# Summing four routed result rows per token block by one reduction over the row index into PSUM, in a Mamba + mixture-of-experts layer

## What was changed

Before, the four rows (k = 0..3) of both blocks of a pair are halved by one SBUF addition of 1024 elements a partition, halved again by one of 512, and added to `res` by a third of 512. After, each block has one `tensor_reduce` over k, which reads 1024 elements a partition and writes 256 to PSUM bank 3, and one addition of 512 elements adds both blocks' sums from PSUM to `res`. The first block's reduction stands where the first halving stood; the second's stands in the same iteration, behind `act_low`. The `y_pair` buffer is free again once both reductions are done (`pair_used` counts 2 a pair), where before it was free after the addition to `res` in the SUM_QUADS iteration.

```diff
+        SUM_BANK = 3
@@ load_pair
-                at_least(sp_, f"pair_used{i % 2}", i // 2)
+                at_least(sp_, f"pair_used{i % 2}", 2 * (i // 2))
@@ VectorE
-            def pair_half(i):
-                y = y_pair[i % 2]
+            summed = psum[:, SUM_BANK, :].rearrange("p (b d) -> p b d", d=D)
+
+            def sum_results(i, blocks):
+
                 at_least(dve, f"pair_in{i % 2}", 32 * (i // 2 + 1))
-                V.tensor_tensor(y[:, :, 0:2, :], y[:, :, 0:2, :], y[:, :, 2:4, :], ALU.add).then_inc(s["pair_halved"], 1)
+                V.tensor_reduce(summed[:, blocks, :], y_pair[i % 2][:, blocks, :, :].rearrange("p b k d -> p b d k"),
+                                axis=AX_X, op=ALU.add).then_inc(s[f"pair_used{i % 2}"], 1)
 
             def sum_pair(i):
-                y, x2 = y_pair[i % 2], res[:, 2 * i:2 * i + 2, :]
-                at_least(dve, "pair_halved", i + 1)
-                V.tensor_tensor(y[:, :, 0, :], y[:, :, 0, :], y[:, :, 1, :], ALU.add).then_inc(s["pair_added"], 1)
+                x2 = res[:, 2 * i:2 * i + 2, :]
+                at_least_alone(dve, f"pair_used{i % 2}", 2 * (i // 2 + 1))
+                V.tensor_tensor(x2, x2, summed[:, :, :], ALU.add).then_inc(s["pair_added"], 1)
                 at_least(dve, "pair_added", i + 1)
-                V.tensor_tensor(x2, x2, y[:, :, 0, :], ALU.add).then_inc(s[f"pair_used{i % 2}"], 1)
-                at_least_alone(dve, f"pair_used{i % 2}", i // 2 + 1)
                 for b in range(2 * i, 2 * i + 2):
                     V.bn_stats(o_stats[:, b, :], res[:, b, :]).then_inc(s["o_bn"], 1)
@@ iteration
                 if q in HALF_QUADS:
-                    pair_half(HALF_QUADS.index(q))
+                    sum_results(HALF_QUADS.index(q), slice(0, 1))
                 late_first(q)
...
                 act_low(j, u)
...
+                if q in HALF_QUADS:
+                    sum_results(HALF_QUADS.index(q), slice(1, 2))
                 late_last(q)
                 if q == SENT + 1:
                     pick(SENT)
                 if q in SUM_QUADS:
                     sum_pair(SUM_QUADS.index(q))
```

More of the change, by code:

```diff
@@ L231, in mamba_moe @@
             y_in0 y_in1 y_in2 y_in3 y_in4 y_in5 y_in6 y_in7 y_in8 y_in9 y_in10 y_in11 y_in12 y_in13 y_in14 y_in15
-            pair_in0 pair_in1 pair_halved pair_added pair_used0 pair_used1 y_paired y_total
+            pair_in0 pair_in1 pair_added pair_used0 pair_used1 y_paired y_total
             cut_done
@@ L401, in mamba_moe @@
         SPARE_BANK = 6
+        SUM_BANK = 3
+        assert all(a < b for a, b in zip(SUM_QUADS[:-1], HALF_QUADS[1:])) and LATE_TABLE + 1 < HALF_QUADS[0]
         def dt_bank(t, c):
@@ L2283, in _ @@
             for i in range(len(SUM_QUADS), BLOCK_PAIRS):
-                pair_half(i)
+                sum_results(i, slice(0, 1))
+                sum_results(i, slice(1, 2))
                 sum_pair(i)
```

## What the kernel has to compute

```python
# first: x = layernorm(x + (mamba(x) + x))
topk_w = topk_w / (topk_w.sum(-1, keepdims=True) + 1e-20) * SCALE
cw = (one_hot(topk_idx, E) * topk_w[..., None]).sum(1)
act = silu(einsum('nh,eih->nei', xf, Wg)) * einsum('nh,eih->nei', xf, Wu)
y = einsum('nei,ne,ehi->nh', act, cw, Wd)
shared = silu(xf @ Ws_g.T) * (xf @ Ws_u.T) @ Ws_d.T
ffn = x + (y + shared)
x = layernorm(x + ffn)
```

## Where the time went without the edit

| what | value |
|---|---|
| time, median of 3 (range) | 547.38 us (547.13 to 548.02) |
| the profiled execution, time / span | 546.79 us / 545.1 us |
| TensorE (matmul) busy, share of the span | 516.5 us, 95% |
| VectorE busy | 415.2 us, 76% |
| ScalarE busy | 376.9 us, 69% |
| GpSimd busy | 326.3 us, 60% |
| mean granted TensorE clock | 0.994 |
| stretch 435 to 458 us: TensorE / VectorE busy of 23.00 us | 23.00 / 18.96 us |
| stretch 503 to 514 us: TensorE / VectorE busy of 11.00 us | 9.98 / 10.41 us |
| stretch 514 to 530 us: TensorE / VectorE busy of 16.00 us | 16.00 / 13.76 us |
| share of time the DMA engines are busy, 458 to 481 us | 0.95 |

### Profiler output for the unedited kernel

One profiled execution on the slowest core, in us unless ns is written; L12 is line 12 of the kernel. 1 busy time (PEld: TensorE's weight loads), 2 busy tenths in 40 slices (PEclk: granted clock), 3 DMA queues, 4 the chain that ended last, 5 costly groups with the idle time before them and its releaser, 6 DMA issues.

```text
span 545.1 us, 11730 instructions
## 1 busy us (share of the span) xinstructions
PE 516.5 (95%) x3157; PEld 443.6 (81%) x3157; DVE 415.2 (76%) x1111; ACT 376.9 (69%) x961; POOL 326.3 (60%) x361
## 2 busy tenths in 40 slices
PE   5898899999999999999998999999999999999994
PEld 4687586686877868778676889999999999999893
DVE  4888598897997979989797847535444379879985
ACT  4694867948668486683745557778777787777753
POOL 3412013128657476576877777777777777777710
PEclk9999999999999999999999999999999999999998
DMA  7995403224233342312399867986666899997996
GB/s 165 289 267 180 164 38 118 78 83 142 77 132 110 121 143 72 138 68 102 109 290 401 267 221 252 303 272 206 202 219 190 275 307 336 339 308 271 303 389 204
DMA packets 70151, 111.06 MB, mean 204 GB/s; under 512 B 12260, under 2 KB 53477, under 8 KB 69576
## 3 DMA queue, kind: packets, MB, share of 16 engines
q1 hardware_dynamic: 56856, 74.36, 43.7%
q0 software_dynamic: 12672, 35.67, 17.6%
q10 hardware_dynamic: 560, 0.27, 0.2%
HBM read 61.63 MB, written 49.69 MB: 204 GB/s over the span
## 4 chain that ended last, share of the span: by engine, by line
PE 61%; SPq 12%; DMA 7%; DVE 6%; issue 6%; ACT 6%; POOL 1%; ACTq 0%; POOLq 0%; DVEq 0%
PE psum L792 8%; PE psum L733 5%; PE psum L735 5%; PE psum L734 5%; PE psum L862 4%; PE psum L767 4%; DMA tiles_in<-x_buf 4%; PE psum L986 4%; PE psum L988 4%; PE psum L987 4%; PE psum L970 3%; SPq L461 3%; SPq L557 3%; DMA gu_hi_buf<-w_hi_now 2%; PE psum L1010 2%
## 5 line engine op out<-in xcount | busy, mean ns | idle before, releaser
L665 POOL DMA_INDIRECT x_buf<-row,row_id x128 | 129.1, 1009 | 51.3 <-issue 35.6
L657 POOL TENSOR_TENSOR m<-xc,zs 128x512 f32<-128x512 f32 x32 | 41.4, 1315 | 93.2 <-DVE shift L1530 55.0
L986 PE MATMUL psum<-ew_gu_hi,t_hi 128*128 x286 | 83.6, 292 | 0.4 <-issue 0.4
L988 PE MATMUL psum<-ew_gu_hi,t_lo 128*128 x286 | 80.8, 282 | 0.0
L987 PE MATMUL psum<-ew_gu_lo,t_hi 128*128 x286 | 80.8, 282 | 0.0
L1452 DVE SCALAR_TENSOR_TENSOR xc<-psum,cw_taps,xc 128x511 f32<-128x511 f32 (+2 forms) x96 | 70.7, 738 | 6.3 <-ACT halo_x L1121 4.8
L722 POOL DMA_INDIRECT y_buf<-y_out,y_ids x56 | 57.4, 1026 | 16.9 <-issue 12.7
L792 PE MATMUL psum<-wout,m 128*128 128x256 f32 x256 | 57.3, 382 | 1.1 <-DVE m L1487 0.6
L2058 DVE TENSOR_TENSOR e_act<-g_act,psum 128x512 f32<-128x512 f32 x36 | 24.6, 683 | 43.4 <-ACT g_act L1290 41.2
L792 PEld LDWEIGHTS psum<-wout,m 128*128 128x128 f32 x256 | 48.0, 190 | 10.0 <-DVE sp L1479 3.1
L733 PE MATMUL psum<-x_hi,win_hi 128*128 128x512 f32 x128 | 53.1, 415 | 2.5 <-issue 1.2
(11 more groups left out here) (256 smaller groups left out, 1397.6 us busy)
## 6 DMA issues: line engine op xcount, KB each, us to landing
tiles_in<-x_buf SPq DMA_DIRECT2D x143, 144.0 KB
y_pair<-y_buf SPq DMA_DIRECT2D x20, 512.0 KB
y_in<-y_buf SPq DMA_DIRECT2D x12, 512.0 KB, 7.8
xT<-in_x_T SPq DMA_DIRECT2D x8, 512.0 KB, 4.2
xtok<-in_x_tok SPq DMA_DIRECT2D x8, 512.0 KB, 3.5
gu_hi_buf<-w_hi_now SPq DMA_DIRECT2D x8, 512.0 KB, 3.8
x_buf<-pad_row SPq DMA_DIRECT2D x17, 144.0 KB
raw_gu<-in_wg_T SPq DMA_DIRECT2D x16, 128.0 KB, 3.2
```

Of the source, the lines that this page charges most:

```text
L665: nc.gpsimd.indirect_dma_start(out=x_buf, out_offset=bass.IndirectOffsetOnAxis(ap=row_id[t % ROWS][:, b, k:k + 1], axis=0), in_=row[t % RO ...
L986: pe.matmul(o, t_hi[par][:, k, r], w_hi, start=k == 0, stop=False)
L988: mm = pe.matmul(o, t_lo[par][:, k, r], w_hi, start=False, stop=k == KD - 1)
```

## Measured

New time over old: 1.0234, so slower.

The changed kernel took 560.33 us (median of 9 runs, 558.78 to 563.68) beside 547.79 us for the kernel before (10 runs): a ratio of 1.0234, 95% interval 1.0208 to 1.0260, so 2.3% slower, or 12.5 us. The time lies outside the predicted range.

What follows compares the result with a forecast made beforehand. TensorE was taken to bound the kernel from iteration 22, VectorE close behind; 0.4 us carried from iteration 33, 0.5 from 34, 1.1 from 35's second reduction and some 0.1 for 33's start, summed as +1.2 us, gave 548.6 us (547.1 to 550.0).

Steps and rivals of the forecast that it cites:

- What bounds the kernel there: From iteration 22 on TensorE is hardly ever idle; VectorE's work counts only where it is later than TensorE needs it.
- The price of the reduction: Each reduction reading 1024 elements was estimated at 1.22 us, so a pair becomes 3.13 us, 0.53 us more.
- How much of it reaches the end: Of 5.3 us more VectorE work over ten pairs, most falls into slack of about 0.7 to 1 us an iteration.
- the forecast of +1.2 us: The sum of the delays predicted for the end of the kernel, mostly from the second reduction of iteration 35.
- only 0.1 us: Term added for the start of iteration 33, some 0.1 us.
- 0.4 us of lag that VectorE carried on: Term for VectorE's delay carried over from iteration 33 into 34 and 35, where it has no idle left: 0.4 us.
- the picks: Behind iteration 35's second reduction they start 2.0 us later; TensorE takes them up 1.1 us later, moving the end as much.
- The early release: Buffer free up to one iteration earlier, SyncE's queue loses a 9.8 us wait; would end at 546.2 us; chance of faster 0.15.

## Afterwards

### Why the prediction was wrong

The change made the kernel 2.3% slower, and the main cause is the order in which the reductions read SBUF. With `p b k d -> p b d k` a reduction of 1024 elements takes one element from each of four rows in turn, 1 KB apart, and it took 2.00 us. With everything else kept and four neighbouring elements added instead (which gives other sums), it took 1.22 us and the kernel 550.25 us beside 547.82 us for the kernel before. So of the 2.3% that the change cost, 0.3% (interval 0.15 to 0.5%) stands with the new operations, places and releases, and the other 2.0% is the order of reading.

- **What bounds the kernel there.** The prediction said that TensorE is hardly idle from iteration 22 on, that VectorE follows close behind, and that VectorE's work counts where it comes late. This held. TensorE's matmuls waited 8.7 us for VectorE's multiplication in the changed kernel between 434 and 520 us, 0.2 us before.
- **The price of the reduction: the step that failed.** It took one reduction of 128 elements (286 ns), which read neighbours, and the slope of additions, which read whole rows, and gave 1.22 us for 1024 elements. That is right for neighbours (1220 ns measured), and wrong by 0.78 us for the rows as this change reads them (2000 ns). None of the rows that it used showed an operation on SBUF in that order, and the prediction carried the price over without asking about the order. A pair (two blocks, so two reductions and an addition) so costs 4.68 us and not 3.13 us, 2.08 us more than before and not 0.53.
- **The Trainium skill, SBUF — State Buffer, the note on SBUF cachelines behind the port table (Door 1: The DMA port swizzle),** says that SBUF has lines of 16 bytes, that at least two hits in a line are needed for full bandwidth, and that an access that crosses to a new line pays. The runs agree on fp32: elements 4 and 8 bytes apart took 1.22 us a reduction, 16 bytes apart 2.0 us, 64 bytes 1.90 to 1.95 us and 1 KB 2.00 to 2.03 us. The same note calls a stride of 4 fp32 free; the measured 2.00 us at 16 bytes says that it is not, and the measurement decides. Nor did every crossing pay: pairs 1 KB apart, where each access goes to another line than the one before, were added and reduced at the fast rate (434 ns for 256 elements, 709 ns for 512).
- **The Trainium skill, VectorE: DVE Perf Modes, the perf-mode tier table,** puts `tensor_reduce` and fp32 `tensor_tensor` at the same 1x mode. The trace agrees as long as neighbours are read: 1220 ns against 1219 ns for 1024 elements.
- **How much of it reaches the end.** The prediction let 0.7 to 1 us an iteration vanish in slack. With 4.68 us a pair the slack is used up in nearly every iteration: VectorE works without a gap from 437 to 443 us, an iteration with a whole pair takes 7.8 us instead of 5.65, and the next one or two win back only part. Of VectorE's 19.5 us more, 12.6 us show between iterations 22 and 35. This step was too kind even at 1.22 us a reduction. With neighbours read, the kernel lost 0.33%, 1.8 us (interval 0.8 to 2.8), and the forecast of +1.2 us lies in that, but by luck: in its profiled run the time from iteration 22 to 35 was 76.05 us, 2.85 us more than the 73.20 before, nearly all of it ahead of iteration 33, a stretch for which the prediction's sum had only 0.1 us, and 0.4 us of lag that VectorE carried on. What comes behind iteration 35 was only 0.35 us longer, where the prediction had laid most of its sum (the picks, which TensorE takes up at the end).
- **The early release.** The `y_pair` buffer comes free earlier, and the prediction named this as the strongest way to a gain. VectorE no longer holds the load queue for 9.8 us (the longest such wait is 6.8 us), but no run is faster than before. There was little to win: between 434 and 520 us of the kernel before, TensorE's matmuls waited 0.6 us for tile loads. The release alone was not tried.
- **A second loss behind the first.** The clock of TensorE fell after its two longest waits for VectorE, 2.24 us for the multiplication of iteration 33 and 1.94 us for that of iteration 35. TensorE's timeline of the changed kernel shows both waits and the eight matmuls behind the second. Below it is the table by stretch (us, then busy us of PE, PEld, DVE, ACT, POOL, then the granted clock as a share of 2.4 GHz, DMA share, GB/s):

```profile
508.75 1.11 PE L998 MATMUL psum<-ident,e_act 128*128 128x128 f32 x4 [2.24 <-DVE e_act L2060]
...
521.72 0.55 PE L998 MATMUL psum<-ident,e_act 128*128 128x128 f32 x3 [1.94 <-DVE e_act L2060]
522.11 3.57 PE L1066 MATMUL psum<-res,ident 128*128 128x256 f32 x8
```

```profile
500.00:508.00 8.00, 5.62 (x46) 5.42 (x46) 7.72 (x17) 4.35 (x16) 4.92 (x5) 1.00 0.65 218
508.00:514.00 6.00, 5.25 (x32) 5.25 (x33) 4.62 (x14) 2.33 (x6) 1.97 (x2) 0.72 0.52 189
...
521.02:524.00 2.98, 2.28 (x8) 1.91 (x9) 2.98 (x5) 1.69 (x5) 1.97 (x2) 0.69 1.02 411
```

Behind the first wait, matmuls that start 0.12 us apart at 2.4 GHz start 0.21 us apart, at 1.2 GHz. About eleven of them lose an estimated 11 x 0.09 = 1 us, and the transposes ahead of them took 0.5 us longer (1.11 us instead of 0.60). Behind the second wait the eight matmuls of `res` took 3.57 us, where they took 1.89 us in the kernel before at the full clock; this 1.7 us is more than the 1.4 us by which the part behind iteration 35 grew. So an estimated 3 us of the 13.4 us between the two profiled runs went this way. It follows from the waits and is not a cause of its own: with neighbours read, the mean granted clock of the profiled run was 0.994 as before. Nor does the loss need it: executions of the changed kernel with a mean granted clock of 0.993 took 558.78 to 563.68 us, and those with 0.986 took 560.31 to 563.65 us.

The new place of the second reduction and the early release are not the cause either: with the reduction put back to where the old second addition stood, which also puts the release back, the kernel was slower still, 563.96 us.

### What to carry to other kernels

Before a chain of additions becomes one reduction over another index, look at how far apart in SBUF the elements are that it reads one after the other: in fp32, four rows taken in turn read at 1.8 ns an element and not at 1.05, and three contiguous additions (2.60 us a pair) beat two such reductions and an addition (4.68 us). They would win in the fast order too (2 x 1.22 + 0.68 = 3.12 us): an addition that writes 1024 elements reads 2048 and took 1219 ns, and a reduction took 1220 ns to read 1024. So count the elements that an addition writes, and those that a reduction reads. An estimate from rows is only good for the order of reading that the rows had; a price for a new order wants a row of its own. And where VectorE is within a microsecond of TensorE in each iteration, its added work goes to the end once the slack is used up: with one, then both blocks read in the slow order the kernel was 1.2% and 2.3% slower.

### What the runs showed of the hardware

- fp32 from SBUF on VectorE, reductions of 1024 elements by fours: 1.22 us with elements 4 or 8 bytes apart, 1.90 to 2.06 us with 16 bytes, 64 bytes and 1 KB. The distance beyond 16 bytes makes hardly any difference.
- It isn't a matter of reductions: additions and a one-input multiplication of 256 elements took 613 to 622 ns where an input takes four rows in turn or moves 16 bytes forward at each element, and 703 ns where both inputs take four rows in turn.
- Two places in turn are free: pairs 1 KB apart were added in 434 ns (256 elements) and reduced in 709 ns (512 elements), the fast rate; four in turn are not. Why that is so is not settled here.
- PSUM or SBUF as destination made no difference that explains anything: 512 far elements into SBUF took 1.02 to 1.08 us, and the slow rate of the reductions into PSUM gives an estimated 1.07 us.
